# Second experts scatter gated answers to token order; the closing stage loads plainly

## The edit

Each slot row grows from 256 to 264 floats: behind the token's normed row it carries the token's number, its second expert and its two gates. An empty slot carries a large number there. The experts of layer 1 get a function of their own, written out without a loop: it works out gate and destination row from these four numbers, multiplies the answers by the gate and scatters them to a buffer in token order (first choices, then second choices). That buffer is cleared during attention too, with the tile of empty rows that replaces the tile of zeros. During the experts the normed rows of all tokens are loaded to SBUF. `combine` loads the gated answers in plain transfers, all issued at its start, adds them on VectorE over whole units, finds the moments for two units at a time with the helper `Moments` that `layer_one` has (a square root by Newton steps), and ScalarE scales.

```diff
+ROW = D + 8
...
-        "zero": st.sb("zero", [P, FILL]),
...
-    PIECES = [rt["E"] * rt["C"] * D // (P * FILL) for rt in ROUTERS]
-    assert PIECES == [2 * ((N - 1) // NBUF - 1), (N - 1) // NBUF]
+    PIECES = [rt["E"] * rt["C"] * D // (P * FILL) for rt in ROUTERS] + [ROUTERS[1]["K"] * T * D // (P * FILL)]
+    assert PIECES == [2 * ((N - 1) // NBUF - 1), (N - 1) // NBUF, 2 * ((N - 1) // NBUF - 1)]
...
+        empty = st.sb("empty", [P, FILL // D, ROW])
...
-                dst = dram[f"slots{r}"].rearrange("(n p m) d -> n p (m d)", p=P, m=FILL // D)
-                sp.dma_start(dst[n], c["zero"][:]).then_inc(filled, 16)
+                name, width = (("slots0", D), ("slots1", ROW), ("answers1", D))[r]
+                dst = dram[name].rearrange("(n p m) d -> n p m d", p=P, m=FILL // D)
+                sp.dma_start(dst[n], empty[:, :, 0:width]).then_inc(filled, 16)
...
+            sp.wait_ge(emptied, 2)
...
                     if p < 2:
                         fill(0, 2 * j + p)
+                        fill(2, 2 * j + p)
                     else:
                         fill(1, j)
...
+            pool.wait_ge(setup, 1)
+            pool.memset(empty[:, :, 0:D], 0.0).then_inc(emptied, 1)
+            pool.memset(empty[:, :, D:ROW], BIG).then_inc(emptied, 1)
...
-def combine(nc, dram, gidx, gate, out_dram):
...
-                sp.dma_start(dst[u], y1[u % 2][:]).then_inc(stored[u % 2], 16)
+                sp.dma_start(dst[u], y1[u % 2][:, :, 0:D]).then_inc(stored[u % 2], 16)
...
+                pool.wait_ge(y1_ready, u + 1)
...
             def gates(u):
-                then(dve.tensor_scalar(valid[:], slot[:], BIG, None, ALU.is_lt))
                 dve.wait_ge(exp_done, u + 1)
-                d.did(dve.tensor_reduce(sm[:], ex[:, :, 0:E], AX.X, ALU.add))
-                then(dve.tensor_tensor(slot[:], slot[:], valid[:], ALU.mult))
-                d.did(dve.tensor_copy(gidx[:, u], slot[:]))
+                if u >= 2:
+                    dve.wait_ge(scattered[u % 2], 16 * NT * K * (u // 2))
+                d.did(dve.tensor_copy(y1[u % 2][:, :, D], token[:, u]))
+                d.did(dve.tensor_copy(y1[u % 2][:, :, D + 1], topf[:, :, 1]))
+                then(dve.tensor_reduce(sm[:], ex[:, :, 0:E], AX.X, ALU.add))
                 then(dve.reciprocal(sm[:], sm[:]))
-                then(dve.tensor_tensor(valid[:], valid[:], sm[:].unsqueeze(2).to_broadcast([P, NT, K]), ALU.mult))
-                then(dve.tensor_tensor(gate[:, u], ex[:, :, E:], valid[:], ALU.mult))
+                d.did(dve.tensor_tensor(y1[u % 2][:, :, D + 2:D + 2 + K], ex[:, :, E:],
+                                        sm[:].unsqueeze(2).to_broadcast([P, NT, K]), ALU.mult))
...
+                    gates(t - 3)
                     slots(t - 3)
...
-                if last:
-                    gates(t - 3)
-                if held:
...
+def experts_one(nc, c, ew, dram, y1, y1_in):
+    rt = ROUTERS[1]
+    E, C, K = rt["E"], rt["C"], rt["K"]
+    TL = C // P
+    N = E * TL
+    NBUF = ew.NBUF
+    w1, w2, b1, b2 = ew.w1, ew.w2, ew.b1, ew.b2
+    w1_in, w2_in = ew.w1_in, ew.w2_in
+    with ExitStack() as ctx:
+        st = Stage(nc, ctx, "f")
+        ew.add_buffers(st, NBUF)
+        xs = [st.sb(f"xs{p}", [P, TL, ROW]) for p in range(NBUF)]
+        xT = [st.sb(f"xT{t}", [P, DT, P]) for t in range(2)]
+        hT = [st.sb(f"hT{t}", [P, FT, P]) for t in range(2)]
+        ys = [st.sb(f"ys{p}", [P, TL, D]) for p in range(2)]
+        row = [st.sb(f"row{p}", [P, TL], I32) for p in range(2)]
+        offset, first = st.sb("offset", [P, TL]), st.sb("first", [P, TL])
+        gate = [st.sb(f"gate{p}", [P, TL]) for p in range(2)]
...
+        block = ctx.enter_context(nc.Block())
+        @block.sync
+        def _(sp):
+            def load_slots(e):
+                src = dram["slots1"].rearrange("(e n q) d -> e q n d", e=E, q=P)[e]
+                sp.dma_start(xs[e % NBUF][:], src).then_inc(x_in[e % NBUF], 16)
+            for e in range(NBUF):
+                load_slots(e)
+                if e >= ew.AHEAD:
+                    ew.load_first(sp, e, e)
+                    ew.load_second(sp, e, e)
+            for e in range(E - NBUF):
+                sp.wait_ge(hid_done, 2 * TL * (e + 1))
+                sp.wait_ge(row_ready, e + 1)
+                load_slots(e + NBUF)
+                ew.load_first(sp, e + NBUF, e)
+                sp.wait_ge(biased, TL * (e + 1))
+                ew.load_second(sp, e + NBUF, e)
+            for u in range(UNITS):
+                src = dram["normed1"].rearrange("(u n q) d -> u q n d", u=UNITS, q=P)
+                sp.dma_start(y1[:, u], src[u]).then_inc(y1_in, 16)
...
+        @block.gpsimd
+        def _(pool):
+            for n in range(N):
+                e, i = n // TL, n % TL
+                pool.wait_ge(row_ready, e + 1)
+                hold(pool, y_ready, n + 1)
+                pool.indirect_dma_start(
+                    dram["answers1"], bass.IndirectOffsetOnAxis(ap=row[e % 2][:, i:i + 1], axis=0),
+                    ys[e % 2][:, i, :], None, bounds_check=K * T - 1, oob_is_err=False)\
+                    .then_inc(scattered[e % 2], 16)
+            for p in range(2):
+                pool.wait_ge(scattered[p], 16 * N // 2)
+        @block.vector
+        def _(dve):
+            d = Done(dve, own)
+            def copy_x(n):
+                dve.wait_ge(x_turned, n + 1)
+                dve.tensor_copy(xT[n % 2][:], ps_x[:]).then_inc(x_copied, 1)
+            def place(e):
+                token, other, g0, g1 = (xs[e % NBUF][:, :, D + i] for i in range(4))
+                if e >= 2:
+                    dve.wait_ge(scattered[e % 2], 16 * TL * (e // 2))
+                d.did(dve.tensor_scalar(offset[:], other, float(e), float(T), ALU.is_equal, ALU.mult))
+                d.did(dve.scalar_tensor_tensor(out=first[:], in0=other, scalar=float(e), in1=g0,
+                                               op0=ALU.not_equal, op1=ALU.mult))
+                d.did(dve.scalar_tensor_tensor(out=gate[e % 2][:], in0=other, scalar=float(e), in1=g1,
+                                               op0=ALU.is_equal, op1=ALU.mult))
+                d.wait()
+                d.did(dve.tensor_tensor(gate[e % 2][:], gate[e % 2][:], first[:], ALU.add))
+                dve.tensor_tensor(row[e % 2][:], offset[:], token, ALU.add).then_inc(row_ready, 1)
+                d.hold()
+            def answer(n):
+                t, e, i = n % 2, n // TL, n % TL
+                p, j = e % NBUF, e // NBUF
+                dve.wait_ge(y_done, n + 1)
+                dve.wait_ge(w2_in[p], 32 * (j + 1))
+                if i == 0:
+                    place(e)
+                dve.tensor_tensor(ys[e % 2][:, i, :], ps_y[t][:], b2[p][:], ALU.add).then_inc(biased, 1)
+                dve.wait_ge(biased, n + 1)
+                dve.tensor_scalar(ys[e % 2][:, i, :], ys[e % 2][:, i, :], gate[e % 2][:, i:i + 1], None,
+                                  ALU.mult).then_inc(y_ready, 1)
+            copy_x(0)
+            for n in range(N):
+                if n + 1 < N:
+                    copy_x(n + 1)
+                if n:
+                    answer(n - 1)
+            answer(N - 1)
+def combine(nc, dram, y1, y1_in, out_dram):
+    K = ROUTERS[1]["K"]
+    GROUP = 2
+    NX = 4
+    with ExitStack() as ctx:
+        st = Stage(nc, ctx, "g")
+        ans = [[st.sb(f"ans{u}_{k}", [P, NT, D]) for k in range(K)] for u in range(UNITS)]
+        y = [st.sb(f"y{p}", [P, NT, D]) for p in range(NX)]
+        norm = Moments(st, "norm", GROUP * NT)
+        ans_in = [st.sem(f"ans_in{u}") for u in range(UNITS)]
+        stored = [st.sem(f"stored{p}") for p in range(NX)]
+        own, y_ready = st.sem("own"), st.sem("y_ready")
+        block = ctx.enter_context(nc.Block())
+        @block.sync
+        def _(sp):
+            for u in range(UNITS):
+                for k in range(K):
+                    src = dram["answers1"].rearrange("(k u n q) d -> k u q n d", k=K, u=UNITS, q=P)[k, u]
+                    sp.dma_start(ans[u][k][:], src).then_inc(ans_in[u], 16)
+            for u in range(UNITS):
+                sp.wait_ge(y_ready, u + 1)
+                dst = out_dram.rearrange("(u n q) d -> u q n d", u=UNITS, q=P)
+                sp.dma_start(dst[u], y[u % NX][:]).then_inc(stored[u % NX], 16)
+            for p in range(NX):
+                sp.wait_ge(stored[p], 16 * UNITS // NX)
+        @block.scalar
+        def _(act):
+            for u in range(UNITS):
+                v = u // GROUP
+                act.wait_ge(norm.ready, v + 1)
+                if u >= NX:
+                    act.wait_ge(stored[u % NX], 16 * (u // NX))
+                for i in range(NT):
+                    m = u % GROUP * NT + i
+                    ins = act.activation(y[u % NX][:, i, :], ans[u][0][:, i, :], ACT.Identity,
+                                         bias=norm.shift[v % 2][:, m:m + 1], scale=norm.rs[v % 2][:, m:m + 1])
```

(153 more changed lines are left out.)

## The computation

```python
x = _layernorm(x + _L1_attn_ref(x, ...))
logits = x_flat @ router_w + router_b            # 4096 tokens, 8 experts
gates = softmax(logits, axis=-1)
_, topk_idx = top_k(gates, 2)
pos = cumsum(expert_mask, axis=0) - 1            # place of a token in its expert
valid = expert_mask & (pos < 640)                # capacity; a later token is dropped
buf[e, pos] = x_flat                             # only where valid
h = gelu(buf @ w1 + b1)                          # 256 -> 1024
out = h @ w2 + b2                                # 1024 -> 256
y = sum over chosen e of out[e, pos] * gates[e] * valid
x = _layernorm(x + y)
```

## Baseline

| | before |
|---|---|
| median of 3 runs | 2296.2 us |
| profiled execution, device time | 2295.09 us |
| its span | 2293.4 us |
| TensorE busy | 1809.8 us (79%) |
| VectorE busy | 1001.1 us (44%) |
| ScalarE busy | 812.8 us (35%) |
| GpSimd busy | 508.5 us (22%) |
| moved from and to HBM | 252.19 MB read, 85.98 MB written |
| mean rate of the fastest slices (18 to 24 of 40) | 340 to 346 GB/s |

### Its profile

One profiled execution on the slowest core, in us unless ns is written; L12 is line 12 of the kernel. 1 busy time (PEld: TensorE's weight loads), 2 busy tenths in 40 slices (PEclk: granted clock), 3 DMA queues, 4 the chain that ended last, 5 costly groups with the idle time before them and its releaser, 6 DMA issues. The chain is left out here.

```text
span 2293.4 us, 40288 instructions
## 1 busy us (share of the span) xinstructions
PE 1809.8 (79%) x13152; PEld 1310.6 (57%) x13152; DVE 1001.1 (44%) x2708; ACT 812.8 (35%) x1701; POOL 508.5 (22%) x612
## 2 busy tenths in 40 slices
PE   7949998989896562899999992688888739999800
PEld 4513333333332552799999992466766639999800
DVE  3447787778782685011111112566775421111055
ACT  3405555556554220233333330444444213333210
POOL 3321111111111366000000004545634220000073
PEclk9959999999997775899999996898988769999955
DMA  5892455365434441899999994353422134320077
GB/s 168 244 153 41 98 110 102 87 115 88 112 47 135 143 124 44 295 346 343 342 344 346 340 338 151 78 94 85 87 56 54 22 112 128 123 63 24 25 161 130
DMA packets 294722, 338.29 MB, mean 148 GB/s; under 512 B 57342, under 2 KB 256180, under 8 KB 292928
## 3 DMA queue, kind: packets, MB, share of 16 engines
q1 hardware_dynamic: 279232, 304.95, 47.4%
q0 software_dynamic: 15360, 31.51, 6.4%
HBM read 252.19 MB, written 85.98 MB: 147 GB/s over the span
## 5 line engine op out<-in xcount | busy, mean ns | idle before, releaser
L1294 ACT ACTIVATE e_hT<-e_ps_h,ew_b 128x128 f32<-128x128 f32 x832 | 237.0, 368 | 498.3 <-PE e_ps_h L1270 498.3
L597 ACT ACTIVATE a_prob<-a_ps 128x1024 f32<-128x1024 f32 (+3 forms) x384 | 301.5, 810 | 290.9 <-PE a_ps L521 289.6
L629 DVE TENSOR_REDUCE a_mpart<-a_ps 128x1 f32<-128x512 f32 (+3 forms) x432 | 271.3, 666 | 47.8 <-PE a_ps L512 28.2
L509 PE MATMUL a_ps<-a_kop,a_qop 96*128 96x512 bf16 (+3 forms) x768 | 249.8, 347 | 48.6 <-DMA a_val<-s_values 28.5
L1270 PE MATMUL e_ps_h<-e_xT,e_w 128*128 128x128 f32 x1984 | 231.7, 275 | 0.0
L1270 PEld LDWEIGHTS e_ps_h<-e_xT,e_w 128*128 128x128 f32 x1984 | 226.6, 192 | 0.1
L1246 PE MATMUL e_ps_y<-e_w,e_hT 128*128 128x256 f32 x992 | 224.0, 379 | 0.0
L509 PEld LDWEIGHTS a_ps<-a_kop,a_qop 96*128 96x128 bf16 x768 | 76.5, 100 | 256.5 <-DVE a_mpart L629 150.9
L1977 POOL DMA_INDIRECT m_ans<-s_answers,k_gidx x96 | 91.5, 953 | 516.2 <-POOLq L2289 482.7
L521 PE MATMUL a_ps<-a_qop,a_kop 98*128 98x512 bf16 (+3 forms) x768 | 187.0, 333 | 17.2 <-issue 13.8
L1312 DVE TENSOR_TENSOR e_ys<-e_ps_y,e_b 128x256 f32<-128x256 f32 x62 | 26.3, 424 | 395.6 <-PE e_ps_y L1246 395.6
(11 more groups left out here) (237 smaller groups left out, 2391.8 us busy)
## 6 DMA issues: line engine op xcount, KB each, us to landing
e_w<-w SPq DMA_DIRECT2D x76, 1024.0 KB, 7.9
ew_w<-w SPq DMA_DIRECT2D x68, 1024.0 KB, 8.7
s_slots<-c_zero SPq DMA_DIRECT2D x13, 1024.0 KB, 8.6
a_qop<-s_qparts SPq DMA_DIRECT2D x192, 64.0 KB, 4.2
a_kop<-s_kparts SPq DMA_DIRECT2D x96, 128.0 KB, 4.6
s_values<-p_vpad SPq DMA_DIRECT2D x32, 256.0 KB, 3.6
a_val<-s_values SPq DMA_DIRECT2D x16, 512.0 KB, 7.6
e_xs<-s_slots SPq DMA_DIRECT2D x64, 128.0 KB, 7.2
```

The source lines that it names most:

```text
L509: mm = pe.matmul(dst, qop[p][0:KR, q // QT, h0 + h, (q % QT) * P:(q % QT + 1) * P], kop[p][0:KR, h0 + h, k0:k0 + kn], start=True, stop=not ...
L597: act.activation(prob[:, n % 4, 2 * u:2 * u + 2, 0:w], ps_2[u][:, :, 0:w], ACT.Exp, scale=DK ** -0.5).then_inc(exped, 1)
L629: dve.tensor_reduce(dst, src, AX.X, ALU.max).then_inc(maxed, 1)
L1294: act.activation(hT[t][:, f, :], ps_h[t][f // 4][:, f % 4, :], ACT.Gelu, bias=b1[:, e, f:f + 1]).then_inc(gelu_done, 1)
```

## A guess before measuring

No engine was taken as full in the old closing stage; VectorE waited for gathers and normed rows. New stage 10 + 48 + 7 = 65 us against 121.6, gain 56, net about 52 after costs: 2244 us, range 2229 to 2260.

## Measured

Run time went down by 2.5%.

| | before | after |
|---|---|---|
| median | 2298.1 us (4 runs, 2296.09 to 2301.89) | 2241.33 us (4 runs, 2235.4 to 2244.46) |
| ratio after / before | | 0.975, 95% interval 0.973 to 0.9771 |
| profiled execution | 2295.09 us | 2235.4 us |
| its span | 2293.4 us | 2232.9 us |
| last expert answer to the end of the span | 121.6 us | 65.3 us |

The kernel became 56.8 us faster by the medians. It is called the closing stretch from here on.

A forecast was written before the change was run, and what follows sets the result against it.

The forecast's parts named there:

- Its three terms: New closing stage: 10 us to the first landed load, 48 of VectorE, 7 of last scaling and store; 65 us.
- The start: Closing stage, last answer to first landed load: 10 us, of which 5.1 is the old kernel's store and barrier.
- a sum of its own: Costs given back outside the closing stage; gate product and scatter at the end of the experts, 1 to 2 us.
- VectorE's 48 us: Closing stage: eight units of additions and statistics, 33 us, plus four roots with aggregates, 15 us.
- The tail: End of the closing stage: ScalarE's last scaling and the last store, 7 us, against 3.4 after its operation before.
- The DMA terms: New closing stage: 8.4 MB of answer loads and 4.2 MB of stores at 340 GB/s, 37 us, less than VectorE needs.
- A step that failed: Old closing stage: no engine full; VectorE waits for 64 gathers about 1.25 us apart and normed rows loaded two units ahead.
- The sum: Closing stage 65 us against 121.6 in the old kernel's trace, a gain of 56, net about 52.
- Given back: Costs elsewhere: gate product and scatter 1 to 2 us, gates ahead of slots 1.5, eight more fills during attention 1.
- the strongest way to a slower kernel: Attention: fills delay small loads some 3 us in each of 16 steps, 48; with experts' 10, about 2303 us; slower 0.02.
- the rival: Fills in attention cost 48 us, experts' unrolled code and scatters 10, eating the gain: about 2303 us; slower 0.02.
- lighter gate work: Fewer small gate operations may return some time; no size given.

The follow-up runs named there:

- half of the gathers from one row: Changed kernel with gathers by index back in the closing stage, and all gathers of the last four units reading row 0: 2299.12 us.

## Looking back

### Why the prediction was right, and which of its steps missed

**Outcome.** Forecast were 2244 us (2229 to 2260) and a gain of some 52 us; measured were 2241.33 us and 56.8 us, ratio 0.975 (0.973 to 0.9771).

**Main cause.** The closing stretch, from the last expert answer to the end, fell from 121.6 to 65.3 us in the profiled executions, 56.3 us where the medians differ by 56.8, because GpSimd's 64 gathers by index are gone and because VectorE, then the limit, has less to do. In steps:

- 121.6 to 106.1 us, or 15.5: reads of a single row. The old kernel let every dropped choice gather row 0 of the answers, 5409 of 8192. With a dropped choice's gather sent to the row of its token's number instead, the kernel took 2284.14 us in place of 2297.6; 1.2 of the 15.5 us are an earlier start of the stage. The changed kernel reads no row more than once.
- 106.1 to 86.3 us, or 19.8: the gathers' issue, one every 1.25 us on GpSimd, for which VectorE still waited 35.4 us. With the old closing stage kept whole and only its gathers replaced by plain loads from an answer buffer in token order, the kernel took 2266.84 us.
- 86.3 to 65.3 us, or 21.0: VectorE's shorter chain, 5.65 us a unit in place of 8.42 (85.2 us of stretch and 2266.2 us with only the arithmetic put back). Loads that wait for no buffer are 1.1 of it at most.

The order of these steps matters. With gathers by index in the otherwise changed kernel the stretch was 106.0 us and the time 2288.45: the new arithmetic gained nothing there, as 64 issues 1.25 us apart set the end; from the last gather's issue to the end it was 17.6 us with it and 15.5 with the old. (That the stretches are alike, 106.0 and 106.1, is chance: this variant's gathers began 3.5 us later after the last answer, and were issued 5.6 us faster, as they waited for no buffer.) Batching the moments before the gathers were gone would have looked worthless.

**The closing stage, 65 us forecast, 65.3 measured.** Its three terms missed by little, in both directions. The start, from last answer to first landed load, was put at 10 us and took 12.5: the stage now begins 7.05 us after the last answer (2174.68 - 2167.63) where it began 5.1 after it (2176.90 - 2171.81), and the other 5.5 are the first loads. The added 1.95 is not the scatter's own time: it is issued at 2168.47 and lands 2.4 us later, and then nothing moves for some 3.7 us before the first load is issued, where that pause was under 2 us before. What fills it was not tried. The prediction had 1 to 2 us for the gate product and the scatter in a sum of its own. VectorE's 48 us were 45.3: a whole-unit addition took 1.22 where 1.2 was estimated, but the small operations that make a square root for two units, with the aggregates ahead of them, took 3.2 us (2188.29 to 2191.46) and not 3.8. The tail was put at 7 and took 7.5.

**The DMA terms.** The prediction put the transfers of the new stage at 37 us by 340 GB/s, less than VectorE's work. That held: the loads ran at 348 GB/s and VectorE waited for data once.

**A step that failed: what limited the stage before.** The prediction said that no engine was full in the old closing stage, and laid the waits to gathers issued 1.25 us apart and to normed rows loaded only two units ahead. From 2241 to 2254 us the DMA engines were in fact full, at 1.03 with 117 GB/s, and gathers landed 11 us after issue where they had taken 3 at first. The DMA engines' mean share over the stage (0.74) hid it; and the late normed rows (21.8 us to land) were a result of it, not of the two buffers: with the dropped choices' gathers spread and two buffers as before they landed in 5.8 us, and VectorE waited for none. The sum survived only because it took the old stage's length from the trace, whatever filled it. With the gathers spread, the old stretch was 106.1 us, so some 15 us of the gain were won by something that the prediction did not name: luck, as far as its reasoning goes.

A page of the Trainium skill bears on this reading: Perfetto Trace Analysis, DMA Instruction — SWDGE (GPSIMD), says that the recorded end of such an instruction is the end of descriptor generation and not of the data's movement. The trace agrees: the gather's own record stays at 0.95 us while its landing goes from 2.8 to 11 us.

**Given back.** Of the costs outside the closing stage, gates worked out ahead of the slot numbers in layer one's last unit were put at 1.5 us; from the logits of the last unit to its slot numbers it went from 4.6 to 5.1 us (1852.18 to 1856.74, and 1845.55 to 1850.61), 0.5. The eight added fills during attention, put at 1 us and named as the strongest way to a slower kernel, cost nothing that shows: attention ended at 717.8 us before and at 717.2 after. The experts, written out without a loop and with 40 scatters, took 307.1 us in place of 305.1, but with the old experts (the dropped choices spread) it was 307.3, so no cost of theirs is shown; the rival had 10 us for them.

**Layer one.** In the profiled pair it ended 6 us earlier, by luck of the clock as far as the runs tell. The kernel after began its last routing at 1846.1 us at a mean granted clock of 0.90, and the kernel before at 1852.7 at 0.87. The changed layer one with gathers put back began it at 1859.2 at 0.86, and with the old gate operations added at 1858.7 at 0.85. Adding these operations gave 2245.44 us, 4.1 more with overlapping runs, within some 2 us of the kernel after where the clocks of two runs are alike, and a layer one no later than in a variant without them. So lighter gate work is not shown to gain anything, and a small cost or gain there stays open.

### What to carry to other kernels

Ask of every gather what index its unused entries carry: here a default of 0 made them all read one row, which filled the DMA engines while the busy times of the compute engines showed nothing. Follow a gather by the time from issue to landing, in several windows, and not by its record on GpSimd. Where each consumer needs one row by index from a producer that passes its rows one by one anyway, let the producer scatter while its queue is idle, so that the last stage loads plainly; only then shorten the arithmetic behind it, which showed no gain here as long as the gathers set the pace.

### What the runs showed of the hardware that was not expected

- Gathers of 128 rows of 1 KB that name one and the same row moved 78 GB/s with the DMA engines' gather queue at 98.2% (half of the gathers from one row, 2240 to 2270 us); gathers of distinct rows landed in 2.7 us in the same run, at a pace set by their issue, and plain loads of the answers ran at 348 GB/s in the kernel after. What in the memory path is responsible was not tried.
- Such gathers slow the transfers of the other queue too: a 512 KB load of normed rows landed in 6.6 us early in the old closing stage and in 21.8 us late in it, and in 5.8 us at the same place when the gathers were spread. The Trainium skill (DMA: Bandwidth & Descriptors, Queues, rings and completion order) states that each DMA engine serves its queues in turn, a packet at a time; the trace agrees in so far as the plain loads went on beside the slow gathers and shared their delay.
- Scattered order alone costs nothing that shows here: gathers by slot number, with the dropped ones spread, landed in 2.8 us, and gathers of rows in token order in 2.7 us, both issued 1.25 us apart.
